# Forgetting attention: the first half's preparation moved into the Gelu layer, and the order of rounds and units

## The diff under test

The first group's projections, splits, decay sums and stacking run inside the Gelu layer's second group, at the chunks that the tables `GELU_PE`, `GELU_ACT` and `GELU_DVE` name, and 33 of the 34 lead units at its chunks 25 to 32. The second group's preparation runs inside the first eight steps of Forgetting (`MAIN_PE`, `MAIN_ACT`, `MAIN_DVE`), together with the norm of the Gelu layer's second group. The order of steps becomes first group round 0, first group round 1, second group round 0, second group round 1; the units follow the same order, spread by the table `DUE` (step, units done by then). The rows of ones come by transfers from an input rather than from GpSimd and ScalarE, and the stack is 70 rows high instead of 128 (67 instead of 96 for units). GpSimd's queue issues the transfers of the maxima, which the SP queue issued before. Buffers and banks are laid out anew to go with it. `gelu_act`, `prepare_act`, `prepare_dve` and the rest of `prepare_pe` hold the same operations as the loop over groups held before, named part by part.

```diff
-        return self.bank[4 if self.apart(n) else 0 if n == LN[4] else 2]
+        return self.bank[4 if self.apart(n) else 0 if n in (LN[4] - 1, LN[4]) else 2]
 
     def forth(self, n):
 
-        return self.bank[5 if self.apart(n) else 1 if n == LN[4] else 3]
+        return self.bank[5 if self.apart(n) else 1 if n in (LN[4] - 1, LN[4]) else 3]
 
...
+                if g and c in net.forget.GELU_UNITS:
+                    for u in net.forget.gelu_units(c, 0):
+                        net.forget.unit_pe(pe, u)
...
+                if g:
+                    net.forget.gelu_pe(pe, c)
+                if g and c in net.forget.GELU_UNITS:
+                    for u in net.forget.gelu_units(c, 1):
+                        net.forget.unit_pe(pe, u)
...
+                if g:
+                    net.forget.gelu_act(act, ch, c)
 
...
+                if g:
+                    net.forget.gelu_dve(dve, ch, c)
 
...
     KEY_PARTS = (3, 3, 2)
-    ROUNDS = 2
-    BLOCKS = 8
-    STEPS = 24
-
-    LEAD, DELAY, AHEAD = 34, 3, 4
+    BLOCKS, STEPS = 8, 48
+    DECAY, MAXIMA, ROWS = 64, 67, 70
+
+    LEAD, DELAY = 34, 3
+    DUE = ((4, 34), (6, 54), (10, 71), (14, 104), (21, 137), (28, 170), (36, 200))
     SCALES = (float(FD) ** -0.5, 1.0)
 
-    LEAD_BANKS, RING_BANKS, PV_BANK, LAST_BANK = (0, 1, 3, 4, 5, 6, 7), (0, 1, 3), 2, 3
+    LEAD_BANKS, RING_BANKS, PV_BANK, LAST_BANK = (2, 3, 0), (1, 0, 3), 2, 3
+    PREP_BANKS = ({"q": 0, "k": 2, "z": 3, "v": 0}, {"q": 3, "k": 0, "z": 1, "v": 3})
     QK_CASTS, CASTS, RESTS = 6, 9, 6
-    STACK_DMAS = {(0, 0): 14, (0, 1): 14, (1, 0): 17, (1, 1): 11}
+    STACK_DMAS = {(0, 0): 16, (0, 1): 14, (1, 0): 16, (1, 1): 14}
     SENT = ("f_sent_even_parts", "f_sent_odd_part", "f_sent_even_parts")
-    OUT = 15
+    OUT = 39
+
+    GELU_PE = {11: ("project",), 16: ("values",)}
+    GELU_ACT = {13: ("cast0", "abs"), 15: ("cast1", "softplus"), 17: ("cast2", "f0"), 19: ("f1",), 21: ("f2",)}
+    GELU_DVE = {14: ("rest0",), 16: ("rest1", "scan"), 18: ("sub0", "values"), 20: ("sub1",)}
+    GELU_UNITS = {**{c: (2, 2) for c in range(25, 32)}, 32: (2, 3)}
+    MAIN_PE = {1: ("forth",), 2: ("project",), 4: ("values",)}
+    MAIN_ACT = {1: ("xT",), 3: ("cast0", "abs"), 4: ("cast1", "softplus"), 5: ("cast2", "f0"), 6: ("f1",), 7: ("f2",)}
+    MAIN_DVE = {3: ("rest0",), 5: ("rest1", "scan", "values"), 6: ("sub0",), 7: ("sub1",)}
 
...
+        self.order = [(r, (g, s, j)) for g in range(NG) for r in range(2) for s in range(2) for j in range(4 * g + 4)]
...
     def block(self, b):
 
-        return b // 4, b // 2 % 2, b % 2
+        return b // 2 % 2, b // 4, b % 2
 
...
+        net = self.net
+        first = sum(map(sum, self.GELU_UNITS.values()))
+        pe.wait_ge(net["f_unit_read"], first)
+        net.norm_pe_back(pe, LN[4] - 1)
+        for u in range(first, self.LEAD):
+            self.unit_pe(pe, u)
+        done = self.LEAD
+        for n, (r, step) in enumerate(self.order):
+            upto = self.due[n]
+            third = (upto - done) // 3
+            self.scores_pe(pe, n, 0)
+            for u in range(done, done + third):
+                self.unit_pe(pe, u)
+            self.scores_pe(pe, n, 1)
+            for u in range(done + third, done + 2 * third):
+                self.unit_pe(pe, u)
+            if n:
+                self.values_pe(pe, n - 1)
+            for u in range(done + 2 * third, upto):
+                self.unit_pe(pe, u)
+            done = upto
+            if self.slot_ended(n):
+                self.turn_out_pe(pe, n - 2)
+            for part in self.MAIN_PE.get(n, ()):
+                self.prepare_pe(pe, 1, part)
+            if n >= self.OUT:
+                self.early_pe(pe, n - self.OUT)
+        self.values_pe(pe, self.STEPS - 1)
+        self.turn_out_pe(pe, self.STEPS - 1)
+        self.heads_pe(pe, 1, 2)
+        self.project_pe(pe, 1, 3)
+
+    def gelu_pe(self, pe, c):
+
+        for part in self.GELU_PE.get(c, ()):
+            self.prepare_pe(pe, 0, part)
+
...
+    def gelu_units(self, c, half):
+
+        first = sum(sum(n) for k, n in self.GELU_UNITS.items() if k < c) + (self.GELU_UNITS[c][0] if half else 0)
+        return range(first, first + self.GELU_UNITS[c][half])
+
+    def prepare_pe(self, pe, g, part):
+
+        net = self.net
         xT = net.xT[0]
...
         net.norm_dve_y(dve, n, twice=True)
-        for g in range(NG):
-            cols = slice(g * GW, (g + 1) * GW)
-            za, over = self.decay[:, cols], self.over[:, cols]
-            total = self.rest[2][0:16, cols]
+        for u in range(sum(map(sum, self.GELU_UNITS.values())), self.LEAD):
+            self.unit_dve(dve, ch, u)
+        net.norm_dve_stats(dve, ch, n)
+        net.norm_dve_apply(dve, n)
...
+    def gelu_dve(self, dve, ch, c):
+
+        net = self.net
+        if c == 12:
+            dve.wait_ge(net["w4_loaded"], 16 * 6)
+            dve.tensor_copy(self.mask_n, self.mask_n32)
+            ch.link(dve.tensor_copy(self.mask_t, net.mask))
+        for part in self.GELU_DVE.get(c, ()):
+            self.prepare_dve(dve, ch, 0, part)
+        if c in self.GELU_UNITS:
+            for half in range(2):
+                for u in self.gelu_units(c, half):
+                    self.unit_dve(dve, ch, u)
+
...
     def pool(self, pool, ch):
 
         net = self.net
-        net.layer_start(pool, 4)
+        self.send_maxima(pool, 0)
         net.norm_pool(pool, LN[4] - 1)
+        for b in range(1, self.BLOCKS):
+            self.send_maxima(pool, b)
         net.norm_pool(pool, LN[4])
 
...
-            for g in range(NG):
-                forget.send_splits(sp, g)
-            for b in range(2):
-                forget.send_maxima(sp, b)
-            forget.stack_round1(sp)
-            for b in range(2, 4):
-                forget.send_maxima(sp, b)
+            forget.fill_ones(sp, 0, io["f_ones"])
+            forget.send_splits(sp, 0)
+            sp.wait_ge(net["out_ready"], LN[4])
+            forget.fill_ones(sp, 1, io["f_ones"])
+            forget.stack_round1(sp, 0)
+            forget.send_splits(sp, 1)
+            forget.stack_round1(sp, 1)
+            sp.wait_ge(net["f_unit_read"], forget.turns[5] + 1)
             for dst, src in loads5:
                 load(sp, "w5_loaded", dst, src)
-            for b in range(4, forget.BLOCKS):
-                forget.send_maxima(sp, b)
```

More of the change, by code:

```diff
@@ L1585, in __init__ @@
         self.e = a.take(2, 4, GW)
+        self.decay_parts = [a.take(3 * GW // 2).bitcast(BF16).rearrange("p (s t) -> p s t", s=3) for _ in range(NG)]
         m = net.mid
         m.at = 0
[L1589 to L1594, removed]
+        self.rest, self.parts, self.decay, self.over, self.total = [], [], [], [], []
+        for x in (Arena(self.e.rearrange("p a b c -> p (a b c)")), m):
+            self.parts.append([x.take(3 * GW // 2).bitcast(BF16).rearrange("p (s t) -> p s t", s=3) for _ in range(2)])
+            self.rest.append([x.take(GW) for _ in range(2)])
+            self.decay.append(x.take(GW)[0:16, :])
+            self.over.append(x.take(GW)[0:16, :])
+            self.total.append(x.take(GW)[0:16, :])
         t = net.late
@@ L1604, in __init__ @@
         self.oT = t.take(GW)
+        self.last = t.take(1)[0:16, :]
         self.plan, self.turns = self.plan_units()
         self.due = self.plan_due()
+        self.order = [(r, (g, s, j)) for g in range(NG) for r in range(2) for s in range(2) for j in range(4 * g + 4)]
         self.banks = self.plan_banks()
@@ L1625, in plan_units @@
                 end = max(k for k, x in enumerate(rows) if x[0] == b)
-                if i == min(end + self.DELAY, len(rows) - 1):
+                if i == min(end + (0 if b == 1 else self.DELAY), len(rows) - 1):
                     turns.append(len(plan))
@@ L1642, in plan_due @@
-        return due
-    def steps(self):
-        return [(g, s, j) for g in range(2) for s in range(2) for j in range(4 * g + 4)]
-    def pe(self, pe):
-        net, bank = self.net, self.net.bank
+        due, done, at = [], self.LEAD, -1
+        for n, upto in self.DUE:
+            due += [done + (upto - done) * (k - at) // (n - at) for k in range(at + 1, n + 1)]
+            done, at = upto, n
+        return due + [done] * (self.STEPS - len(due))
+    def pe(self, pe):
+        net = self.net
[29 more added lines that the diff above has]
+        self.project_pe(pe, 1, 3)
@@ L1652, in pe @@
+    def gelu_pe(self, pe, c):
[6 more added lines that the diff above has]
+        net = self.net
         xT = net.xT[0]
-        pe.wait_ge(net["w4_loaded"], 16 * 6)
-        for g in range(NG):
+        banks = self.PREP_BANKS[g]
+        if part == "forth":
+            net.norm_pe_forth(pe, LN[4] - 1)
+        elif part == "project":
@@ L1655, in pe @@
             xg = xT[:, g * GW:(g + 1) * GW]
+            pe.wait_ge(net["w4_loaded"], 16 * 6)
             net.group_start(pe, 4, g)
[L1657 to L1665, removed]
+            if g:
```

(190 more changed lines are left out.)

167 lines of the change are left out of this document (49 added, 118 removed).

## What the kernel has to compute

```python
# second layer, feed-forward: the Gelu layer
h = gelu(einsum('btd,edf->ebtf', x, W1) + b1)
y = einsum('ebtf,efd->ebtd', h, W2) + b2          # 2 shared and 15 gated experts, as 34 chunks of 128 hidden units
out = shared_enc + einsum('ebtd,bte->btd', router_out, gated) + x

# third layer, attention: Forgetting, H = 16 heads of 8
q, k, v = heads(x @ Wq), heads(x @ Wk), heads(x @ Wv)
c = cumsum(log_sigmoid(x @ Wf), axis=-1)
scores = q @ k.T * 8 ** -0.5 + c[..., :, None] - c[..., None, :]
attn = softmax(where(causal, scores, -1e30))
out = (attn @ v) @ Wo
x = layernorm(x + out)
```

## Where the time went without the edit

| quantity | before |
|---|---|
| time, median of 3 runs | 962.67 us (962.21 to 977.25) |
| profiled execution: time, span of the slowest core | 960.17 us, 958.4 us |
| TensorE busy | 815.0 us (85%) |
| VectorE busy | 584.7 us (61%) |
| ScalarE busy | 310.4 us (32%) |
| GpSimd busy | 332.9 us (35%) |
| chain of work that ended last, by engine | PE 58%, DVE 26%, issue 7%, POOL 4%, ACT 3%, DMA 2% |

### One profiled run, no edit

The page is one execution under the profiler, slowest core; times in us unless marked ns, Lnnn a source line. Parts: engine busy times, 40 slices in busy tenths (PEclk is TensorE's granted clock), DMA queues, the critical chain, the costliest instruction groups (busy, mean ns, idle before and its releaser), DMA issues.

```text
span 958.4 us, 11291 instructions; the slowest of 8 cores (953.8 to 958.4 us)
## 1 busy us (share of the span) xinstructions
PE 815.0 (85%) x3930; PEld 419.1 (44%) x3930; DVE 584.7 (61%) x1715; ACT 310.4 (32%) x530; POOL 332.9 (35%) x230
## 2 busy tenths in 40 slices
PE   6889687777869989899999998487998989999953
PEld 3456356555646434344433333233344344344432
DVE  1776689999995664653343335786578433532366
ACT  2343621111110111012433335733644654232323
POOL 0012488888895671732500000000000014434113
PEclk9999988788989999899999998688999989999786
DMA  8102400000000500004000001524400000000200
GB/s 253 34 1 54 140 1 1 1 1 1 1 1 1 189 1 0 1 1 114 1 0 1 0 1 51 106 34 59 149 3 2 1 1 1 0 1 0 88 0 6
DMA packets 15884, 31.14 MB, mean 32 GB/s; under 512 B 4323, under 2 KB 12756, under 8 KB 14420
## 3 DMA queue, kind: packets, MB, share of 16 engines
q1 hardware_dynamic: 15828, 30.42, 11.6%
HBM read 28.52 MB, written 1.70 MB: 32 GB/s over the span
## 4 chain that ended last, share of the span: by engine, by line
PE 58%; DVE 26%; issue 7%; POOL 4%; ACT 3%; DMA 2%; SPq 0%; POOLq 0%; DVEq 0%; ACTq 0%
PE banks L1435 7%; PE banks L1447 6%; DVE late_weights L2021 5%; DVE work L883 5%; PE banks L2174 4%; PE banks L2175 3%; PE banks L1833 3%; PE banks L2218 3%; DVE work L921 3%; PE banks L1809 3%; PE banks L1787 2%; PE banks L615 2%; DVE work L914 2%; PE banks L629 2%; PE banks L1318 2%
## 5 line engine op out<-in xcount | busy, mean ns | idle before, releaser
L236 POOL TENSOR_TENSOR rstd<-variance_eps,constants 128x4 f32<-128x4 f32 (+1 forms) x17 | 16.9, 994 | 385.2 <-DVE variance_eps L220 385.2
L987 POOL TENSOR_TENSOR work<-work 128x1024 f32<-128x1024 f32 x64 | 142.7, 2258 | 7.6 <-ACT work L808 6.5
L2021 DVE TENSOR_REDUCE late_weights<-banks 128x1 f32<-128x512 f32 (+3 forms) x192 | 95.0, 550 | 30.6 <-PE banks L1789 25.2
L1891 ACT ACTIVATE work<-banks 128x1024 f32<-128x1024 f32 (+3 forms) x96 | 74.2, 811 | 73.9 <-PE banks L1811 57.8
L1519 DVE TENSOR_TENSOR work<-work,banks 128x512 f32<-128x512 f32 x60 | 41.2, 687 | 81.4 <-ACT work L1493 81.4
L883 DVE SCALAR_TENSOR_TENSOR work<-banks,work 128x1024 f32<-128x1024 f32 x64 | 76.8, 1211 | 14.6 <-PE banks L694 14.1
L629 PE MATMUL banks<-constants,work 128*128 128x128 f32 x512 | 77.2, 302 | 3.7 <-DVE expert_weights L897 3.6
L694 PE MATMUL banks<-work 128*128 128x512 bf16 x128 | 43.8, 430 | 41.6 <-DVE work L883 40.8
L629 PEld LDWEIGHTS banks<-constants,work 128*128 128x128 f32 x512 | 68.6, 158 | 21.7 <-issue 13.9
L1435 PE MATMUL banks<-xT,expert_weights 128*128 128x512 f32 x136 | 74.0, 629 | 0.0
L1493 ACT ACTIVATE work<-banks,expert_weights 128x512 f32<-128x512 f32 x68 | 46.6, 687 | 83.9 <-PE banks L1435 83.8
(11 more groups left out here) (322 smaller groups left out, 1488.8 us busy)
## 6 DMA issues: line engine op xcount, KB each, us to landing
expert_weights<-in_e_w SPq DMA_DIRECT2D x2, 2176.0 KB
late_weights<-in_t_tw SPq DMA_DIRECT2D x1, 2048.0 KB, 9.5
work<-split_q SPq DMA_DIRECT2D x32, 64.0 KB
expert_weights<-in_t_tw SPq DMA_DIRECT2D x1, 2048.0 KB, 8.5
work<-split_k SPq DMA_DIRECT2D x8, 192.0 KB
expert_weights<-in_e_wg SPq DMA_DIRECT2D x1, 1152.0 KB, 7.3
expert_weights<-in_e_wu SPq DMA_DIRECT2D x1, 1152.0 KB, 9.5
expert_weights<-in_e_wd SPq DMA_DIRECT2D x1, 1152.0 KB, 11.6
```

The costliest lines, as they stand in the source:

```text
L987: pool.tensor_tensor(out=e, in0=bc(fx[:, h, :], 2, PKEYS), in1=bc(ed[:, PH + h, :], 1, PKEYS), op=ALU.mult).then_inc(net["p_pairs"], 1)
L1891: act.activation(self.e[:, n % 2, 2 * pair:2 * pair + 2, lo:GW], net.pairs[2 + pair][:, :].rearrange("p (q t) -> p q t", q=2)[:, :, lo:GW] ...
L2021: dve.reduce_max(self.m[:, r, 2 * it + half, h:h + 1], bank[:, 0:width], AX.X).then_inc(net["f_unit_read"], 1)
```

## Timing with the edit

The edit cost 2.5% of the run time.

| | before | after |
|---|---|---|
| time, median of five runs | 962.21 us | 988.16 us |
| ratio of after to before, 95% interval | | 1.0254 (1.0233 to 1.0276) |
| TensorE busy | 815.0 us | 837.9 us |
| VectorE busy | 584.7 us | 585.4 us |
| ScalarE busy | 310.4 us | 303.6 us |

The kernel became 2.5% slower. The number of matmuls is the same (3930), VectorE works as long as before, and TensorE is busy 23 us longer.

What follows compares the result with a forecast made beforehand. Bound first by a bare preparation with TensorE nearly useless, then by a main loop mostly paced by TensorE, with holes; 46 + 11 + 9 - 15 - 8 = 43 us off 962.7 gave 920 us, 8 in 10 between 900 and 941.

Steps and rivals of the forecast that it cites:

- less bunching and less time at the low clock: In Forgetting's main loop: fewer bunched reductions that TensorE waits for and less low clock, perhaps 9 us off.
- The stretched Gelu layer: In the Gelu layer's second group: 3 us for projections, 3 for ScalarE's detour, 9 for units, 15 us added.
- ScalarE's detour: In the Gelu layer's second group: ScalarE leaves its Gelus for the moved preparation, 3 us added.
- The bare preparation: From the Gelu layer's last product (581.6 us) to the first score matmul (628.2 us): TensorE nearly useless, 46 us off.
- stalls: In the loop's first steps: the second group's normalisation chain and preparation now sit there, 8 us added.
- The wait for maxima: In the main loop: a 10.75 us wait for a queued maxima transfer goes, given its own queue; 11 us off.

## Review

### Why the prediction was wrong

The prediction was 920 us, 43 us faster, with 0.91 on faster by over 2%; measured were 988.2 us, 2.5% slower.

**The main cause: the lower stack costs TensorE its clock.** The change cuts the rows that Forgetting's matmuls multiply, the height of the stack, from 96 to 67 for units and from 128 to 70 for scores. The prediction gave this no price, though the cut stands in the diff; it even counted on some 9 us from less bunching and less time at the low clock. In Forgetting's loop (660 to 760 us) the granted clock went from 0.98 before to 0.66 after on the slowest cores, and from 0.95 to 1.00 down to 0.66 to 0.85 over all eight; that is, much of the time at 1.2 GHz instead of 2.4, with TensorE busy for the same share. Once it had fallen in a gap, it stayed at 0.50 for 21 us with TensorE busy for 20.5 of them, where the kernel before had it back within 4 us of work. Padding the stack back to 96 and 128 rows, with rows that add nothing to the sums and that GpSimd fills instead of two transfers, and leaving all else of the change, took 962.1 us instead of 988.2: 26.1 us, the whole measured loss. Cutting the rows in the kernel before, with one more transfer a round for the rows of ones, cost 14.2 us (977.1 us). So the even pacing and the order did not slow the kernel by themselves; the low stack is dearer with them (26.1 us against 14.2), and why is not shown.

That these 26.1 us are clock and not some other price of the rows can be read from the same stretch of both traces, from 636 us to Forgetting's last product, the changed kernel first and the padded one below it:

```profile
636.00:805.50 169.50, 153.00 (x913) 60.58 (x910) 96.42 (x226) 71.44 (x94) 10.25 (x19) 0.74 0.13 33
...
636.00:779.40 143.40, 121.48 (x899) 51.34 (x895) 91.38 (x221) 69.90 (x93) 10.27 (x19) 0.93 0.16 37
```

Busy time times granted clock is 113 us in both, within rounding: the same work, done at 0.74 of full speed in one and at 0.93 in the other.

The Trainium skill says on the page "TensorE: Matmul & The Clock Gate" (Part 1: The HAM clock gate) that the array runs at 1.2 or 2.4 GHz, throttled by default, and that activity releases it. The two levels agree with this trace's windows of 0.50 and 1.00. Read as if busy time alone counted as activity, the rule does not agree: 20.54 busy us of 21 at 0.50, with units and scores of few rows, say otherwise, and the measurement decides.

**The stretched Gelu layer, mis-sized.** The prediction added 15 us there: 12 us for the projections and units and 3 us for ScalarE's detour. The second group took 90.8 us instead of 68.3, so 22.5: 14.5 us more of TensorE's busy time (82.8 against 68.3) and 8.0 us in which it stood idle, where it had not been idle at all. About half of the idle time is waits for the units' reductions (3.7 us) and half waits for VectorE's gating products and ScalarE's Gelus (4.1 us), most of them behind the preparation from 544 to 557 us.

**The bare preparation, taken off whole.** The prediction took off all 46 us between the Gelu layer's last product and the loop, and gave back 8 us for stalls that the second group's norm and preparation bring into the first steps. But TensorE was busy for 24.1 us of that stretch; the line below it is the loop:

```profile
582.70:628.10 45.40, 24.07 (x105) 12.45 (x105) 33.97 (x84) 27.23 (x32) 1.01 (x1) 0.70 0.42 83
628.10:781.20 153.10, 136.13 (x1041) 58.92 (x1042) 97.13 (x236) 79.77 (x107) 1.01 (x1) 0.96 0.17 39
```

This work moved and did not vanish: part of it is the 14.5 us in the Gelu layer, the rest lies in the loop, where it had no price. The stalls themselves came out near: from 603.6 to 636 us TensorE was idle for 9.9 of 32.4 us, most of it in a wait that ended with VectorE's copy of the second group's values (4.7 us) and one for the first maxima (3.4 us, though that transfer took 9.85 us). Of all 266.8 us from the start of the Gelu layer's second group to Forgetting's last product TensorE had been idle for only 38.3, so a gain of 43 us asked for nearly all its idle time to go, even with part of the gain from the clock.

**The wait for maxima, wrongly booked as a gain.** The prediction took 11 us off because the chain of the kernel before held a transfer of 10.75 us and the maxima got a queue of their own. TensorE itself was idle only 4.1 us at that wait, as the waits of the kernel before show (on the other cores 2.1 us or less):

```profile
PE banks L1809 <- DMA work<-late_weights: 4.1, 1, 4.1
```

and in the changed kernel, with the maxima on GpSimd's queue, these waits became more, not fewer (8.7 to 12.8 us over the cores); first the changed kernel, then the one with the padded stack:

```profile
PE banks L1850 <- DMA work<-late_weights: 8.8, 4, 3.4
...
PE banks L1851 <- DMA work<-late_weights: 10.7, 5, 5.4
```

The largest with the padded stack came from a collision: the maxima landed 7.65 us after the send, against 1.6 to 2.7 us for the three blocks before it, since the next layer's 3.5 MB of weights were asked for 0.26 us earlier. (The very first maxima, sent among transfers that build a stack, took 7.67 us.) Asking for the weights 16 units later took 9.6 us off the padded form (952.5 us). The Trainium skill's page "DMA: Bandwidth & Descriptors" (Issuing engines are not separate DMA queues) says that transfers run on the same DMA engines and interleave whichever engine started them; the trace agrees, with those 7.65 us.

**What was right.** With the old stack height and the weights asked for later, what is left of the change does gain: the kernel is 1.0% faster than before (0.9899, 0.9881 to 0.9917). That is 10 us, not 43. Which of its parts (the moved preparation, the order, the queue) gives it was not run apart.

Of the 68 us between forecast and measurement 26.1 are for the rows and 9.6 for the collision (both by runs, the second in the padded form) and 7.5 for the Gelu layer (by the traces). The other 25 us are what is left of the subtraction. They lie behind the Gelu layer: the prediction took 46 + 11 + 9 - 8 = 58 us off the 198.5 us from its end to Forgetting's last product, and with the rows put back and the weights later this stretch still took 168.6 us, about 30 less. By the traces they are the work of the preparation that had no price and the waits for maxima that stayed, both above; no run separated them.

### What to carry to other kernels

When a change cuts the rows that matmuls contract, as here from 96 and 128 to 67 and 70, price the granted clock and not only the columns: compare the clock column over the same stretch, and see how long it stays low after each gap while the engine is busy. A wait on the chain is worth only the time that the engine itself stood still, and work moved into a full stretch must be added there in full. Before forecasting a gain, hold it against the time for which the busiest engine is idle in the stretch. Do not let a bulk load and a small transfer that the next step waits for hang on the same signal.

### What the runs showed of the hardware that was not expected

- With units and scores of 67 and 70 rows the granted clock stayed at 0.50 for tens of us after a gap although TensorE was busy (20.5 of 21 us in the changed kernel, 30.4 of 32 us in the kernel before with the low stack). With 96 and 128 rows it was back within 4 us of work in the kernel before and after some 6 us in the changed kernel with its stack padded, by rows of ones against zeros, at the same order and columns. Reading only 67 and 99 of the same padded rows lost 9.3 us of the 26.1.
- Three small transfers of maxima landed in about 1.6 us where the DMA engines were busy for 0.05 of the time, and took 7.65 us beside 3.5 MB of weights; the gap of 5.35 us that this left on TensorE cost about 3 us more by the clock, an estimate from the windows behind it (4 us at 0.50 and 7 us at 0.83).
